# Dividing an attention and feed-forward kernel's transfers among three queues

## What was changed

The slot loop's transfers are divided anew. SyncE keeps the attention row stores, their transposed loads and the transposes of the second layer norm, and gets the shear loads. ScalarE issues the mirror writes. GpSimd issues the loads of x, the staged weights, the residual tiles, the x2 stores and the x2 loads, each with the waits that it had. The prologue's transfers stay where they were, save the first two residual tiles, which go to GpSimd behind its weights. Buffers that both queues fill get a second semaphore for the later fills. The output stores stay on SyncE.

```diff
@@ -85,6 +85,7 @@
 GB_AT, SILU_AT, MIX_AT, X2_AT, N1_AT = 76, 22, 104, 75, (130, 130, 134)
 POS = {x: n for n, x in enumerate(ORDER)}
 USE = {(n, c): 1 + sum(1 for m, _ in ORDER[:i] if KIND[m] == KIND[n]) for i, (n, c) in enumerate(ORDER)}
+MWR, SHL = 1, 1
 EARLY = 24
 
 
@@ -158,6 +159,8 @@
     s_ld = {n: sem("ld_" + n) for n in ("c", "crow", "pds", "id", "pos", "mask", "tm", "mur", "muk")}
     s_st = [sem(f"st_full{i}") for i in range(8)]
     s_w = {n: [sem(f"{n}_full{i}") for i in range(parts)] for n, (_, parts) in WHOME.items()}
+    s_sq = [sem(f"st_later{i}") for i in range(4)]
+    s_xq = [sem(f"xt_later{i}") for i in range(3)]
     s_x3 = sem("xt_four")
     s_xt = [sem(f"xt_full{i}") for i in range(3)]
     s_xc = [sem(f"xc_full{i}") for i in range(2)]
@@ -214,14 +217,21 @@
     def sheared(gn):
         return (s_s0[gn], 16) if gn < 2 else (s_sh[gn % 2], 16 * (gn // 2))
 
+    def staged(n):
+        if n < EARLY + 4:
+            return s_st[slot_of(n)], 16 * fill_of(n)
+        return s_sq[slot_of(n)], 16 * ((n - EARLY) // 4)
+
     def xbuf(n):
         if n == 3:
             return xc[0], s_x3, 0
         if n < NTILE:
-            return (xt[n], s_xt[n], 0) if n < 3 else (xt[(n - 4) % 3], s_xt[(n - 4) % 3], (n - 4) // 3 + 1)
+            if n < 10:
+                return (xt[n], s_xt[n], 0) if n < 3 else (xt[(n - 4) % 3], s_xt[(n - 4) % 3], (n - 4) // 3 + 1)
+            return xt[(n - 4) % 3], s_xq[(n - 4) % 3], (n - 10) // 3
         t = n - NTILE
         if t // 3 % 3 == 0:
-            return xt[t % 3], s_xt[t % 3], (6, 5, 5)[t % 3] + t // 9
+            return xt[t % 3], s_xq[t % 3], (3, 2, 2)[t % 3] + t // 9
         if t // 3 % 3 == 1:
             return wt[2][:, 2048 * (t % 3):2048 * (t % 3) + 2048].bitcast(F32), s_xw[t % 3], t // 9
         return (gt[:], acc[:], wt[2][:, 6144:8192].bitcast(F32))[t % 3], s_xf[t % 3], t // 9
@@ -587,7 +597,7 @@
 
         def mod(name, ct):
             n = POS[(name, ct)]
-            v.wait_ge(s_st[slot_of(n)], 16 * fill_of(n))
+            v.wait_ge(*staged(n))
             if ct == 0:
                 if name == "ga":
                     v.wait_ge(d_cc, USE[("sa", 7)])
@@ -902,6 +912,12 @@
                 a.wait_ge(*mirrored(gn - 3))
             a.copy(out=bds[gn % 3][0:112, :], in_=BANK[("bd", gn)][0:112, 0:200]).then_inc(a_bd, 1)
 
+        def mir_write(gn):
+            a.wait_ge(a_bd, gn + 1)
+            a.wait_ge(*sheared(gn - 4))
+            a.dma_start(out=bass.AP(mir[gn % 4].tensor, mir[gn % 4].offset, [[200, 112], [1, 200]]),
+                        in_=bds[gn % 3][0:112, :]).then_inc(s_ma[gn % 4], 16)
+
         def two(ps, nq, rows):
             return ps[0:rows, :].rearrange("p (b w) -> p b w", b=2)[:, :, 0:4 * nq]
 
@@ -995,6 +1011,8 @@
 
         for s in range(NSLOT):
             u = FILL[s]
+            if s - MWR in BD_AT:
+                mir_write(BD_AT[s - MWR])
             if u is not None and u[0] == "q":
                 q_evict(u[1], u[2])
             elif u is not None and u[0] == "v":
@@ -1031,21 +1049,55 @@
             g.tensor_tensor(out=mv[n % 3][0:r, 3:4], in0=mv[n % 3][0:r, 2:3], in1=cNH[0:r, :],
                             op=ALU.pow).then_inc(g_pow, 1)
 
...
+        def load_x(n):
+            x, full, _ = xbuf(n)
+            if n >= 4:
+                g.wait_ge(d_xn, n - 3 if n < 7 else n - 2)
+            g.dma_start(out=x[0:ROWS[n], :], in_=x_in[128 * n:128 * n + ROWS[n], :]).then_inc(full, 16)
+
+        def load_x2(tl):
+            x, full, _ = xbuf(NTILE + tl)
+            if tl < 3:
+                g.wait_ge(d_xn, (17, 15, 16)[tl])
+            elif tl < 6:
+                g.wait_ge(p_v, 40)
+            elif tl < 9:
+                g.wait_ge(d_wg, 16)
+                g.wait_ge(p_v, 40)
+            else:
+                g.wait_ge(d_out, tl - 8)
+            g.wait_ge(s_sx[tl % 2], 16 * (tl // 2 + 1))
+            g.dma_start(out=x[0:ROWS[tl], :], in_=x2d[128 * tl:128 * tl + ROWS[tl], :]).then_inc(full, 16)
+
+        def stage(n):
+            if n >= len(ORDER):
+                return
+            name, ct = ORDER[n]
+            if n >= 8:
+                pn, pct = ORDER[before_in_slot(n)]
+                g.wait_ge(USED[KIND[pn]], USE[(pn, pct)])
+            if KIND[name] == "col":
+                src = wcol_in[1024 * ("ca", "sa", "cb", "sb").index(name) + 128 * ct:1024 * ("ca", "sa", "cb", "sb").index(name) + 128 * ct + 128, :]
+            elif KIND[name] == "mod":
+                src = wmod_in[128 * ct:128 * ct + 128, 1024 * MODCOL[name]:1024 * MODCOL[name] + 1024]
+            else:
+                src = w_in[name][128 * ct:128 * ct + 128, :]
+            g.dma_start(out=stage_buf[slot_of(n)], in_=src).then_inc(staged(n)[0], 16)
+
+        def load_res(tl):
+            if tl >= NTILE:
+                return
+            if tl >= 2:
+                g.wait_ge(s_sx[tl % 2], 16 * (tl // 2))
+            elif tl == 0:
+                g.wait_ge(d_xn, 4)
+            g.dma_start(out=xc[tl % 2][0:ROWS[tl], :],
+                        in_=x_in[128 * tl:128 * tl + ROWS[tl], :]).then_inc(s_xc[tl % 2], 16)
+
+        def store_x2(tl):
+            g.wait_ge(d_po, 2 * tl + 2)
+            g.dma_start(out=x2d[128 * tl:128 * tl + ROWS[tl], :],
+                        in_=xc[tl % 2][0:ROWS[tl], :]).then_inc(s_sx[tl % 2], 16)
 
         def weight(name, parts):
             home, of = WHOME[name]
@@ -1079,24 +1131,44 @@
         weight("wk", range(4))
         weight("wrel", range(2))
         weight("wv", range(2))
+        for tl in range(2):
+            load_res(tl)
         for s in range(NSLOT):
             if s + STS in LN_AT:
                 inv_std(LN_AT[s + STS])
-            if s - 1 in BD_AT:
-                mir_write(BD_AT[s - 1])
-            if s - 1 in SC_AT:
-                gn = SC_AT[s - 1]
-                if gn + 2 < 20:
-                    shear_load(gn + 2)
             for j in range(3):
                 if s == N1_AT[j]:
                     inv_std(NTILE + 3 + j)
+            for name, ct in STG_AT.get(s, ()):
+                stage(POS[(name, ct)] + 4)
+            if s in LN_AT and LN_AT[s] + 3 < NTILE:
+                load_x(LN_AT[s] + 3)
+            if s == X2_AT:
+                for tl in range(3):
+                    load_x2(tl)
+            for b in range(5):
+                for tl, at in POSTS[b]:
+                    if s == BASE[b] + at + 1:
+                        store_x2(tl)
+                    if s == BASE[b] + at + 3:
+                        load_res(tl + 2)
+            if s == N1_AT[0] - 6:
+                for tl in range(3, 6):
+                    load_x2(tl)
             if s == WR_AT:
                 weight("wr", range(2))
             if s == WK2_AT:
                 weight("wk2", range(2))
-        for n in range(NTILE + 6, 2 * NTILE):
-            inv_std(n)
+        for tl in range(6, 9):
+            load_x2(tl)
+        for f in range(6):
+            for n in range(NTILE + 3 * f + 6, min(NTILE + 3 * f + 9, 2 * NTILE)):
+                inv_std(n)
+            if f == 0:
+                store_x2(15)
+                store_x2(16)
+            for tl in range(3 * f + 9, min(3 * f + 12, NTILE)):
+                load_x2(tl)
 
 
     def sync(q):
@@ -1109,31 +1181,20 @@
                         in_=bds[gn % 3][0:112, :]).then_inc(s_m0[gn], 16)
 
         def shear_load(gn):
-            q.wait_ge(s_m0[gn], 16)
-            q.wait_ge(s_mz, 64)
-            q.dma_start(out=shx[gn][0:112, 0:H * KW],
-                        in_=bass.AP(mir[gn].tensor, mir[gn].offset, [[192, 112], [1, H * KW]])
-                        ).then_inc(s_s0[gn], 16)
+            q.wait_ge(*mirrored(gn))
+            if gn < 4:
+                q.wait_ge(s_mz, 64)
+            if gn >= 2:
+                q.wait_ge(v_hd, gn - 1)
+            q.dma_start(out=shx[gn % 2][0:112, 0:H * KW],
+                        in_=bass.AP(mir[gn % 4].tensor, mir[gn % 4].offset, [[192, 112], [1, H * KW]])
+                        ).then_inc(sheared(gn)[0], 16)
 
         def load_x(n):
             x, full, _ = xbuf(n)
...
+            if n >= 4:
+                q.wait_ge(d_xn, n - 3 if n < 7 else n - 2)
+            q.dma_start(out=x[0:ROWS[n], :], in_=x_in[128 * n:128 * n + ROWS[n], :]).then_inc(full, 16)
 
         def stage(n):
             if n >= len(ORDER):
@@ -1148,22 +1209,7 @@
                 src = wmod_in[128 * ct:128 * ct + 128, 1024 * MODCOL[name]:1024 * MODCOL[name] + 1024]
             else:
                 src = w_in[name][128 * ct:128 * ct + 128, :]
-            q.dma_start(out=stage_buf[slot_of(n)], in_=src).then_inc(s_st[slot_of(n)], 16)
-
...
         def store_av(gn):
             b, gi, g0, nq = GRP[gn]
@@ -1222,42 +1268,24 @@
         const("muk", cMK, muk_in)
         for n in range(24, 28):
             stage(n)
-        for tl in range(2):
-            load_res(tl)
 
         for s in range(NSLOT):
-            for name, ct in STG_AT.get(s, ()):
```

(26 more changed lines are left out.)

## The computation

```python
# one layer; x is (4, 4096, 1024), 8 heads of 128, chunks of 12, a context of 24 keys
mod = (silu(c) @ wmod).reshape(4, 6, 1, -1)
sa, ca, ga, sb, cb, gb = (mod[:, i] for i in range(6))
ga = (2 * (ga >= 0) - 1) * maximum(abs(ga), 0.25)      # gb the same
h = layernorm(x) * (1 + ca) + sa
q, k, v = h @ Wq.T, h @ Wk.T, h @ Wv.T                 # q and k scaled
logits = einsum(q, k_ctx) + rel_shift(einsum(q, pos @ Wrel.T))
attn = softmax(tanh(logits / 50) * 50)
x = x + ga * ((attn @ v_ctx) @ Wpost.T)
h = layernorm(x) * (1 + cb) + sb
xr, xk = mu_r * h + (1 - mu_r) * h_prev, mu_k * h + (1 - mu_k) * h_prev
x = x + gb * (sigmoid(xr @ W_r) * (square(relu(xk @ W_k)) @ W_v))
```

## The kernel as it stood

| what | value |
|---|---|
| median of 3 runs | 612.78 us |
| the profiled execution, its own time | 614.62 us |
| its span, slowest core (all: 598.0 to 613.1) | 613.1 us |
| TensorE matmuls busy | 497.5 us (81%) |
| VectorE busy | 376.3 us (61%) |
| ScalarE busy | 230.3 us (38%) |
| GpSimd busy | 68.0 us (11%) |
| DMA from SyncE's queue (q1) | 89.59 MB, 48.3% of the 16 engines' span |
| DMA from GpSimd's queue (q0) | 17.18 MB, 15.7% |
| on the chain that ended last | PE 51%, DMA 21%, DVE 12%, issue 7% |

### One profiled run, no edit

One profiled execution on the slowest core, in us unless ns is written; L12 is line 12 of the kernel. 1 busy time (PEld: TensorE's weight loads), 2 busy tenths in 40 slices (PEclk: granted clock), 3 DMA queues, 4 the chain that ended last, 5 costly groups with the idle time before them and its releaser, 6 DMA issues.

```text
span 613.1 us, 9744 instructions; the slowest of 8 cores (598.0 to 613.1 us)
## 1 busy us (share of the span) xinstructions
PE 497.5 (81%) x3032; PEld 274.8 (45%) x3032; DVE 376.3 (61%) x654; ACT 230.3 (38%) x486; POOL 68.0 (11%) x102
## 2 busy tenths in 40 slices
PE   1106699986757899999898699779769999999996
PEld 1103256544523555555555355435325454545452
DVE  4784003679252667579875349937188897767263
ACT  2121830214522562354436323423405454454421
POOL 4035000001201111013002110001010101010000
PEclk9999899987967899999999799989898999999999
DMA  8999993994698678686974964568726352312021
GB/s 202 338 309 158 170 162 59 262 364 139 190 250 171 195 235 243 148 297 183 274 303 81 169 201 126 177 137 216 218 60 225 74 205 53 142 20 104 1 104 38
DMA packets 64466, 107.39 MB, mean 175 GB/s; under 512 B 35936, under 2 KB 36576, under 8 KB 64416
## 3 DMA queue, kind: packets, MB, share of 16 engines
q1 hardware_dynamic: 56160, 89.59, 48.3%
q0 software_dynamic: 8256, 17.18, 15.7%
HBM read 89.62 MB, written 22.04 MB: 182 GB/s over the span
## 4 chain that ended last, share of the span: by engine, by line
PE 51%; DMA 21%; DVE 12%; issue 7%; SPq 3%; ACT 3%; POOL 1%; DVEq 1%; ACTq 0%; POOLq 0%
PE PD L335 10%; PE PD L439 7%; PE PD L415 6%; PE PAV L439 6%; PE PD L346 5%; DMA a2d<-ao 5%; DMA av<-a2d 5%; PE PSC L439 4%; PE PD L427 3%; PE PAV L427 3%; DMA wt<-wmod 2%; DMA xc<-x_in 2%; DMA wt<-wq 2%; DMA st<-wcol 2%; PE PSC L427 2%
## 5 line engine op out<-in xcount | busy, mean ns | idle before, releaser
L335 PE MATMUL PD<-h,wt 128*128 128x420 bf16 (+2 forms) x592 | 113.9, 348 | 5.4 <-ACT h L885 2.8
L415 PE MATMUL PD<-wt,av 128*128 128x512 bf16 (+1 forms) x264 | 71.4, 429 | 18.9 <-DMA av<-a2d 18.9
L335 PEld LDWEIGHTS PD<-h,wt 128*128 128x128 bf16 x592 | 57.6, 100 | 52.0 <-issue 10.5
L346 PE MATMUL PD<-wt,h 128*120 128x512 bf16 (+1 forms) x320 | 74.1, 386 | 1.5 <-DVE k L654 1.5
L1031 POOL TENSOR_TENSOR mv<-mv,c_nh 128x1 f32<-128x1 f32 (+1 forms) x34 | 30.8, 906 | 335.5 <-DVE mv L555 335.5
L654 DVE TENSOR_SCALAR k<-PD 128x420 bf16<-128x420 f32 (+1 forms) x40 | 23.8, 598 | 50.9 <-PE PD L335 50.8
L346 PEld LDWEIGHTS PD<-wt,h 128*120 128x120 bf16 (+1 forms) x320 | 41.3, 134 | 27.1 <-issue 3.5
L885 ACT ACTIVATE h<-PAV,col_sa,col_ca 128x128 bf16<-128x128 bf16 (+7 forms) x120 | 40.3, 476 | 34.3 <-PE PAV L308 34.0
L693 DVE TENSOR_TENSOR xc<-PD,xc 128x512 f32<-128x512 f32 (+1 forms) x33 | 22.5, 689 | 49.0 <-PE PD L415 47.6
L415 PEld LDWEIGHTS PD<-wt,av 128*128 128x128 bf16 (+1 forms) x264 | 27.5, 108 | 55.8 <-issue 34.3
L896 ACT CAST vt<-PD 120x512 bf16<-120x512 f32 (+1 forms) x40 | 23.5, 590 | 76.4 <-PE PD L346 70.6
(11 more groups left out here) (144 smaller groups left out, 820.1 us busy)
## 6 DMA issues: line engine op xcount, KB each, us to landing
st<-wcol SPq DMA_DIRECT2D x24, 512.0 KB, 7.5
xc<-x_in SPq DMA_DIRECT2D x17, 512.0 KB, 5.3
x2d<-xc SPq DMA_DIRECT2D x16, 512.0 KB, 5.7
out<-st SPq DMA_DIRECT2D x16, 512.0 KB, 2.7
xt<-x_in SPq DMA_DIRECT2D x15, 512.0 KB, 7.8
st<-wmod SPq DMA_DIRECT2D x12, 512.0 KB, 7.2
wt<-wcol SPq DMA_DIRECT2D x8, 512.0 KB, 13.4
st<-wpost SPq DMA_DIRECT2D x8, 512.0 KB, 9.6
```

The lines of the kernel that those rows point to most:

```text
L335: m = t.matmul(out=ps[:, 0:n], lhsT=w[:, 1024 * ct + 128 * ot:1024 * ct + 128 * ot + 128], rhs=hb[b % 3][:, CW * ct + lo:CW * ct + lo + n] ...
L346: mm = t.matmul(out=ps[0:m, 0:512], lhsT=hb[b % 3][:, CW * ct + g0:CW * ct + g0 + m], rhs=wt[2][:, 1024 * ct + 512 * hf:1024 * ct + 512 * ...
L415: m = t.matmul(out=ps[0:r, 0:512], lhsT=avt[tl % 3][:, 128 * h:128 * h + r], rhs=wt[3][:, 1024 * h + 512 * hf:1024 * h + 512 * hf + 512], ...
```

## Forecast, written ahead of the run

The prediction took TensorE's waits and lowered clock between 140 and 460 us as all that could move. Gains of 9 + 4.5 less 3.5 gave 10 us off, 603 us, range 592 to 617.

## Timing with the edit

The edit cost 1.5% of the run time.

The kernel became slower: 624.98 us against 612.45 us (medians of 4 runs each), ratio 1.0149, 95% interval 1.0095 to 1.0203. The undisturbed runs alone, which the ratio compares, put it near 1.0149 x 612.45 = 621.6 us, 9 us more. The profiled execution took 625.18 us; its slowest core is core 2, while the rows of before are of core 5, so single rows compare two cores. The table further down therefore takes all eight.

What follows compares the result with a forecast made beforehand.

Steps and rivals of the forecast that it cites:

- The first 140 us and the part from 460 us on: Outside 140 to 460 us: next to nothing to win, TensorE busy 147.80 of 153 us from 460 us on.
- TensorE's 18.9 us of waiting for attention tiles: Slot loop, four waits for the transposed attention tile: half of the 18.9 us saved, 9 us off.
- Some clock: 140 to 200 us: fewer gaps give back half of 39.49 x (1 - 0.77), 4.5 us off.
- The mirrors: Mirror writes on ScalarE: landing nearer SyncE's 2.5 us than GpSimd's 5.1; gain nothing, as no engine waits long.
- GpSimd's order: Slot loop: reciprocal deviations queue behind GpSimd's x2 store waits and bulk loads; charged 3.5 us.
- strongest opposite case: x2 waits hold back deviations, staged weights; half of 28.9 us costs, 5 won: about 622 us; slower by over 0.5%: 0.23.

## Afterwards

### Why the prediction was wrong

The prediction was 603 us, 10 us faster; the kernel became about 9 us slower.

**Main cause.** One weight load (wr: 4 MB read, 2 MB written, some 20 us until it has landed) now starts at 178.4 us instead of 161.5 (means of eight cores), because GpSimd's program, which issues it, has come to wait for VectorE's residual additions. It falls on the stretch where the third token tile is due, and three transfers that this tile's turn needs are late by it. The tile's transposed attention rows take 18.6 us to land, against 4.1 before; its residual tile, behind wr in the same queue, 15.6 us against 4.8; and the condition vector, a load of 512 KB which VectorE's program takes up just ahead of the tile, 20.2 us against 7.1. VectorE's addition into the tile starts at 204.4 us against 196.2.

No one of the three is the cause alone. On seven of the eight cores the transposed rows and the condition vector came last; TensorE stood idle 10.6 to 13.3 us and VectorE 15.4 to 19.0 us for them. On the eighth, the slowest, the residual tile came last, with 9.2 us. When GpSimd was made to wait for the attention rows, so that the transposed load went out ahead of wr and landed in 6.6 us, the residual tile still took 14.8 us behind wr, and the addition started at 203.2 us. With the residual loads and x2 stores back on SyncE, the transposed load of the tile before took 16.5 us beside wr, and the kernel stayed slower (1.0123 times the old time).

wr stands in slot 19 of 144. Put off to slot 81, the addition starts at 191.6 us in the changed kernel and 189.2 in the old one, so 5.8 of the 8.2 us are wr's and 2.4 the rest of the change's. Those two kernels take 1.0060 and 1.0036 times the old time: with wr late in both, the new division costs 0.24%, not 1.49%, about 1.5 us against 9 (each ratio is uncertain by 0.3 to 0.5%, and in both wr costs again where it now lies, 13 and 7 us at one spot). Issued early, in slot 13, the addition starts at 198.9 us. The old kernel, made to issue wr 11 us later and otherwise left as it was, takes 1.0058 (1.0020 to 1.0096) times its time. So the stall at this tile is shown to be wr's in the main; that wr is also most of the 9 us rests on the pair of kernels with wr late.

**The first 140 us and the part from 460 us on would not move.** Right: on the mean of the cores the changed kernel is 0.3 us late at 148.8 us, and 10.3 us late near 461 us became 9.8 at the end.

**TensorE's 18.9 us of waiting for attention tiles would halve, as SyncE has only attention traffic.** This step failed; it was to win 9 us. The wait grew to 26.0 us (in the mean of the eight cores from 23.2 to 30.5). The issue did come free of x2 stores, but the transfer got slower: median 6.6 us to landing against 4.2. The prediction counted the waits for a turn and took the time of the transfer itself as given. Before, SyncE's program stopped for the attention rows and sent no bulk meanwhile; now the load at 148 us runs beside five or six bulk loads of GpSimd's and takes 15.1 us against 5.4. With the staged weights put back on SyncE it took 3.5 us, but the shear load behind them went out 9.5 us later and nothing was won (1.0207). The Trainium skill, page "DMA: Bandwidth & Descriptors", section "Issuing engines are not separate DMA queues", says that transfers started from different engines run on the same 16 DMA engines and interleave, and that using several issuers saves only the time of issuing. The trace agrees: 15.1 us beside bulk from another issuer. Something of the expected gain is there once wr is out of the way: with wr in slot 81 of both kernels this wait, from 140 to 470 us, is 12.6 us in the changed kernel and 17.4 in the old one. But TensorE's wait for VectorE's exponentials is then 28.7 us against 12.7, so in all it stands longer.

**Some clock would come back, 4.5 us.** It did not, since there were more gaps and not fewer: from 140 to 200 us the granted clock is 0.78 in the mean of the cores, before and after, from 200 to 270 us it fell from 0.98 to 0.95, and over the whole span it is 0.951 against 0.953. On the slowest core it is 0.90 in the second of these stretches, right behind its stall.

**The mirrors would be nearer 2.5 us on ScalarE, and matter nothing.** The first half failed: 6.2 us, more than the 5.1 on GpSimd (medians of the slowest cores; 5.1 and 4.4 in the mean of the eight). No long wait for them appeared.

**GpSimd's order would cost 3.5 us, through late deviations.** The term was mis-sized and its way misread. VectorE's wait for GpSimd's deviations went only from 4.2 to 6.4 us (means of eight cores). What was left out is that GpSimd's transfers wait in turn too: its waits for landed x2 stores are 57.8 us, one of them 20.4, where SyncE's were 28.9. The prediction's strongest opposite case named these waits, and had them hold back deviations and staged weights; what counted was the weight load, ahead of the residual tile in GpSimd's queue and ahead of the attention rows on the DMA engines.

**What stays open.** The loss near 405 us: between the last two copies of the sheared position scores lie 12.5 us in the changed kernel against 7.8, and 12.6 or 12.8 with wr moved either way, so it is not wr's. There the transposed load took 6.9 us against 3.7, and three x2 loads go out 0.4 us after it from GpSimd; before, they followed it by 8.4 to 11.0 us, as they stood behind the next transposed load in SyncE's own queue. That these cause it was not tried. Nor is it settled by the whole time how much of the loss an early wr gives back (1.0110, 1.0000 to 1.0219), nor how much of a stall at the third tile reaches the end: one execution of the changed kernel with GpSimd's extra wait had its addition at 203.2 us and yet took 612.7 us, while three others of the same kernel took 622 to 624.

### What to carry to other kernels

When transfers move to another queue, list what that queue already issues and find, for each, what it will now stand behind: a weight load that needed nothing may inherit a wait on a compute engine and land where it hurts. A queue of its own gives a small transfer its turn but no bandwidth; look at landing times of the small ones beside bulk, issue them ahead of it where they must go together, and give large loads that are needed late a place of their own in time. Judge such a change at fixed points of the program over all cores: the whole time showed 1.5%, the points showed +5, -11, +14 and +5 us. And ask more than the slowest core what it waited for: here that one core waited for the residual tile, and the seven others for something else.

### What was not expected of the hardware

How long a transposed load took beside the weight load wr went with which of the two was issued first. These are the loads of the third token tile, eight cores each, in the changed kernel and two variants of it (the staged weights back on SyncE; GpSimd waiting for the attention rows), worked out from one execution of each:

```
transposed load issued            loads   us to landing
0.01 to 1.53 us ahead of wr          12     5.6 to 10.0
0.08 to 1.50 us behind wr            12    18.0 to 21.3
```

In the old kernel with wr issued 11 us later, eight such loads, 0.6 to 6.2 us behind wr, took 11.2 to 19.8 us. Whether the same holds beside other transfers was not tried.

A transposed load of 256 KB takes 3 to 5 us with little beside it and 15 to 19 us (means of eight cores) beside much bulk of another queue: 15.1 us after the change, 16.5 us in the old kernel once wr was ahead of it. The trace's view of the transposed tile gives the same for the slowest core, 140 to 170 us, after:

```profile
DMA to landing us min/median/max: 15.5/15.5/15.5
```

and with the staged weights back on SyncE:

```profile
DMA to landing us min/median/max: 3.4/3.4/3.4
```

Mirror writes of 44 KB landed in 6.2 us (median) from ScalarE's queue, 5.1 us from GpSimd's, and 2.5 to 3.2 us for the four that SyncE issues in the prologue.
